# Moving the expert choices and the first rotation by one slot on VectorE

### What is the reference?

```python
x = x + attention(layernorm(x))        # q, k are rotated before the scores:
    # x_rot = stack((x0*c - x1*s, x0*s + x1*c), -1)
h = layernorm(x)
logits = h @ router_w + router_b                       # 8 experts
top_k_logits, expert_indices = top_k(logits, 2)        # the "choices"
expert_probs = softmax(top_k_logits)
pos = running count of each expert's tokens            # its slot in the expert's buffer
o = silu((h_e @ w_c_fc + b) * (h_e @ w_gate + b)) @ w_c_proj + b
x = x + sum over the two choices of expert_probs * o[expert, pos]
```

### What was edited?

For batches below the last, the choice of the first expert is issued in slot 0.7 rather than 1.1 and that of the second in 1.1 rather than 1.2, both ahead of the slot's maximum. The rotation of the first projection goes from 1.3 to 1.4, its addition from 1.4 to 1.5 and its split on GpSimd from 1.5 to 1.6. The start of the kernel (b = -1) keeps its order.

```diff
-                if (g, u) in ((0, 6), (1, 1), (1, 2)) and there(b, 2, 9):
-                    route(chain, b, ((0, 6), (1, 1), (1, 2)).index((g, u)))
+                choose_at = ((0, 6), (0, 7), (1, 1)) if b < BATCH else ((0, 6), (1, 1), (1, 2))
+                if (g, u) in choose_at and there(b, 2, 9):
+                    route(chain, b, choose_at.index((g, u)))
...
-                if (g, u) in ((1, 3), (1, 6), (2, 0), (2, 5)) and there(b, -1, 6):
-                    n = ((1, 3), (1, 6), (2, 0), (2, 5)).index((g, u))
+                turn_at = ((1, 3) if b < 0 else (1, 4), (1, 6), (2, 0), (2, 5))
+                if (g, u) in turn_at and there(b, -1, 6):
+                    n = turn_at.index((g, u))
...
-                if (g, u) in ((1, 4), (1, 7), (2, 1), (2, 7)) and there(b, -1, 6):
-                    n = ((1, 4), (1, 7), (2, 1), (2, 7)).index((g, u))
+                add_at = ((1, 4) if b < 0 else (1, 5), (1, 7), (2, 1), (2, 7))
+                if (g, u) in add_at and there(b, -1, 6):
+                    n = add_at.index((g, u))
...
-                if (g, u) in ((1, 5), (2, 0), (2, 2), (2, 7)) and not first and there(b, 0, 6):
-                    n = ((1, 5), (2, 0), (2, 2), (2, 7)).index((g, u))
+                if (g, u) in ((1, 6), (2, 0), (2, 2), (2, 7)) and not first and there(b, 0, 6):
+                    n = ((1, 6), (2, 0), (2, 2), (2, 7)).index((g, u))
```

### What did one profiled run look like?

One profiled execution on the slowest core, in us unless ns is written; L12 is line 12 of the kernel. 1 busy time (PEld: TensorE's weight loads), 2 busy tenths in 40 slices (PEclk: granted clock), 3 DMA queues, 4 the chain that ended last, 5 costly groups with the idle time before them and its releaser, 6 DMA issues. The chain is left out here.

```text
span 1215.1 us, 22765 instructions
## 1 busy us (share of the span) xinstructions
PE 1173.2 (97%) x8356; PEld 1005.5 (83%) x8356; DVE 731.6 (60%) x1560; ACT 479.7 (39%) x988; POOL 678.9 (56%) x948
## 2 busy tenths in 40 slices
PE   5899999999999999989999999999999999999997
PEld 4566767676767766688999999999999999999987
DVE  7887788888888877765333333343333333335866
ACT  2155555555555555643323333333333233333321
POOL 3434244545454540788655566676666555567773
PEclk9999999999999999999999999999999999999999
DMA  5986755555646553423122132211211221214645
GB/s 134 271 282 177 219 140 158 139 162 139 175 136 155 138 158 122 134 111 109 66 70 67 65 105 75 68 64 61 71 61 62 75 66 66 83 62 153 194 125 165
DMA packets 83678, 148.36 MB, mean 122 GB/s; under 512 B 9951, under 2 KB 61044, under 8 KB 79598
## 3 DMA queue, kind: packets, MB, share of 16 engines
q1 hardware_dynamic: 65664, 111.38, 31.4%
q0 software_dynamic: 7936, 26.34, 6.7%
q10 hardware_dynamic: 9968, 9.19, 2.4%
HBM read 93.57 MB, written 53.61 MB: 121 GB/s over the span
## 5 line engine op out<-in xcount | busy, mean ns | idle before, releaser
L1811 POOL TENSOR_TENSOR al<-hid,ah 128x384 fp32r<-128x384 f32 (+1 forms) x168 | 179.8, 1070 | 205.7 <-DVE ah L1658 205.7
L1622 ACT ACTIVATE fc<-ps,b_fc 128x384 f32<-128x384 f32 (+1 forms) x192 | 115.6, 602 | 441.4 <-PE ps L80 434.8
L1765 DVE SCALAR_TENSOR_TENSOR gated<-ps,b_gate,fc 128x384 f32<-128x384 f32 (+1 forms) x192 | 123.2, 642 | 211.6 <-PE ps L80 209.9
L922 DVE TENSOR_REDUCE mx<-ps 128x2 f32<-128x256 f32 (+3 forms) x256 | 205.7, 819 | 43.3 <-PE ps L491 41.8
L491 PE MATMUL ps<-kst,qst 65*128 65x384 f32 (+3 forms) x512 | 141.3, 357 | 3.3 <-DMA kst<-qk_parts 3.3
L675 ACT ACTIVATE probs<-ps 128x512 f32<-128x512 f32 (+1 forms) x256 | 123.0, 545 | 50.0 <-PE ps L509 49.4
L1752 DVE TENSOR_TENSOR o_sb<-ps,b_proj 128x256 f32<-128x256 f32 x80 | 33.9, 424 | 155.4 <-PE ps L80 144.9
L1585 ACT ACTIVATE hid<-gated 128x384 f32<-128x384 f32 (+1 forms) x192 | 102.7, 535 | 16.9 <-POOL al L1811 9.1
L667 ACT ACTIVATE probs<-ps 128x256 f32<-128x256 f32 (+1 forms) x128 | 62.6, 491 | 116.9 <-PE ps L503 116.1
L1071 POOL TENSOR_TENSOR rope_c<-qk_b,rope_table 128x512 f32<-128x512 f32 x32 | 44.6, 1394 | 108.1 <-ACT qk_b L704 88.9
L80 PE MATMUL ps<-xh,wg_hi 128*128 128x384 f32 (+1 forms) x384 | 103.3, 350 | 0.0
(11 more groups left out here) (214 smaller groups left out, 2496.3 us busy)
## 6 DMA issues: line engine op xcount, KB each, us to landing
qst<-qk_parts SPq DMA_DIRECT2D x62, 256.0 KB, 5.0
kst<-qk_parts SPq DMA_DIRECT2D x62, 256.0 KB, 5.4
qk_parts<-hilo SPq DMA_DIRECT2D x30, 512.0 KB, 4.1
slot_tokens<-zeros POOLq DMA_DIRECT2D x12, 816.0 KB, 6.6
rows<-slot_tokens SPq DMA_DIRECT2D x24, 384.0 KB, 4.7
slot_outputs<-o_sb SPq DMA_DIRECT2D x72, 128.0 KB, 1.7
raw<-in_wf SPq DMA_DIRECT2D x8, 1024.0 KB, 5.4
raw<-in_wg SPq DMA_DIRECT2D x8, 1024.0 KB, 7.3
```

The costliest lines, as they stand in the source:

```text
L922: V.reduce_max(mx[:, g % 2, 2 * pr:2 * pr + 2, i], both[:, :, 0:P * (i + 1)], AXX)\
L1622: A(fc[:, hc % 2, 0:width], ps[:, FC + hc % 2, 0:width], ACT.Identity, bias=b_fc[:, e, hc:hc + 1]).then_inc(fc_out, 1)
L1765: V.scalar_tensor_tensor(gated[:, hc % 2, 0:width], ps[:, GATE + hc % 2, 0:width], b_gate[:, e, hc:hc + 1], fc[:, hc % 2, 0:width], ALU.ad ...
L1811: G.tensor_tensor(al[:, at, 0:width], hid[:, hc % 2, 0:width], ah[:, at, 0:width].bitcast(F32), ALU.subtract).then_inc(al_done, 1)
```

### What were the times without the change?

| | |
|---|---|
| median of 3 runs | 1216.0 us (1214.4 to 1220.25) |
| the profiled execution's own time, its span | 1216.92 us, 1215.1 us |
| TensorE busy, granted clock | 1173.2 us, 0.994 |
| VectorE, ScalarE, GpSimd busy | 731.6, 479.7, 678.9 us |
| 330 to 390 us: TensorE, VectorE, ScalarE, GpSimd busy of 60 us | 59.58, 51.41, 31.93, 29.25 us |

### What did the forecast say?

The prediction took TensorE to bound the attention part, where the change acts. A loss of 4.8 us less 1.8 us given back made 3.0 us, or 1219.0 us, between 1214.0 and 1224.0 us.

### Faster or slower?

Slower: a run takes 0.83% more time than it did.

The change makes the kernel slower: 1228.2 us (median of 5 runs, 1227.3 to 1229.91) against 1217.7 us (5 runs, 1214.4 to 1220.73), a ratio of 1.0083 with a 95% interval of 1.0068 to 1.0099. In a second comparison, on another chip, it took 1226.3 us against 1219.0 us, 1.0059 (1.0039 to 1.0079). One run of the kernel before took 1609.4 us there at a granted clock of 0.657; it is left out of the ratios.

A forecast was written before the change was run, and what follows sets the result against it.

The forecast's parts named there:

- a collision, of the split with the next rotation: GpSimd's split, moved to slot 1.6, may collide with the next rotation and lengthen it; no size was given.
- the forecast's way to a kernel that is no slower: Slack ahead of slot 1.1 in other batches is nearer 1 us, the choice fits, waits removed give 1214.5 us.

### Why was the prediction wrong?

The prediction was 1219.0 us, 3.0 us above the 1216.0 us then measured for the kernel before, with 1224.0 us as its upper bound and within 0.5% as the likeliest outcome. Measured were 1228.2 us against 1217.7 us, and 1226.3 against 1219.0 us on another chip. The cause is two stalls of TensorE: 0.7 to 0.95 us ahead of slot 1.1 in six batches, where the choice (1.1 us) now delays a row maximum, and 1.0 us at slot 1.6 in four batches, where an addition of VectorE stands beside a product of GpSimd and a bank comes free late. The forecast had priced only the first. (Slot 1.6 is step 6 of head group 1 of a batch. The stretch of the batches is the time from slot 2.4 of batch 1 to slot 0.0 of batch 8, 365.6 us before and 373.4 us after.)

1. *The first choice, ahead of slot 0.7's maximum, makes TensorE stand 0.8 us ahead of slot 1.1, 4.8 us in six batches.* Right, and a little too large. The waits are 0.70 us in five batches and 0.95 us in the sixth, 4.4 us in all. With only the choices moved, the stretch of the batches is 4.8 us longer and the runs are 1.0055 (1.0036 to 1.0075) of the kernel before. With the choice put behind that maximum, the wait is gone and one of 0.45 us stands at the next projection.

2. *1.8 us come back, since VectorE has more room later.* This step failed. With only the choices moved, the waits of 0.25 us that the kernel before had ahead of slot 2.1 in four batches stood as before, so the delay gives nothing back. In the full change these four waits are gone, 1.0 us, but it is the moved rotation that removes them: they are gone with it alone. The sine multiplication ahead of the maximum that TensorE waits for there took 1.17 us beside GpSimd's split before, and 0.69 us once the rotation was moved; TensorE also came to it 1.0 us later, and the share of each was not separated.

3. *The moved rotation costs nothing: it reaches VectorE before the maximum of 1.6, which waits for TensorE anyway.* This step failed, and it is the main miss. The rotation took the addition, 0.68 us, with it to slot 1.5. There, in batches 3 to 6, GpSimd's cosine product of the second projection begins at just that moment, behind GpSimd's scatters (indirect DMAs that bring tokens to their experts), and the addition takes 2.1 us. In batch 2, where no scatter delays the product, it begins 0.7 us ahead of the addition, which then takes 1.14 us, and TensorE does not wait. The addition stands ahead of the position product, the VectorE operation that empties the bank of the counted positions, and TensorE waits 1.0 us for that bank in each of four batches. With only the rotation moved, those four waits, 4.0 us in all, are there, the 0.25 us ahead of slot 2.1 are not, and the kernel is 1.0030 (1.0018 to 1.0043) of the kernel before. The forecast named a collision, of the split with the next rotation, and gave it no price; the one that came was between two other instructions.

TensorE's waits then add up to 4.4 + 4.1 - 1.0 = 7.5 us, where the forecast had 4.8 - 1.8 = 3.0 us, and the stretch of the batches grew by 7.8 us. In the forecast's way to a kernel that is no slower, removing the 1.9 us of waits from 1216.0 us gives 1214.1 us and not the 1214.5 us stated; nothing hangs on it.

The cause of the second stall was tested twice. With GpSimd's product moved away the addition fell to 0.68 us, and the wait for the bank was gone; the product then hit the next multiplication (1.53 instead of 0.69 us), TensorE waited 0.62 us three slots later, and the time stayed at 1227.3 us. With the position product ahead of the addition the wait for the bank was gone as well, and 0.78 us came at slot 2.1; this kernel took 1225.4 us against 1226.3 us for the full change. So the loss is VectorE's time held up by GpSimd between slots 1.4 and 2.1, wherever TensorE first notices it. No run took the collision away altogether, so that its time would then come back is argued and not shown.

Together the parts give 4.8 and 2.5 us in the stretch of the batches, the full change 7.8 and, in its second trace, 7.9 us. The remaining 3.0 us of its first trace lie ahead of 122 us; in its second trace that part is 0.5 us. Whether some of them belong to the change was not settled.

### What carries over to other kernels?

An engine that is idle a seventh of the time (VectorE, 51.41 us busy of 60) can still have no room in a given slot: the room is what lies between the end of the last result that the bound engine needs and the moment at which it needs it (here 0.3 us against 1.1 us of moved work). Before an operation of VectorE with two inputs in SBUF is moved, lay GpSimd's timeline beside it: its duration at the old place (0.68 us) says nothing of the new one (2.1 us). And when a wait is taken away, look for it a few slots later before counting it as won.

### What did the runs show of the hardware?

**VectorE and GpSimd shut each other out.** An addition or multiplication of VectorE with both inputs in SBUF, 128x512, takes 0.68 us, and up to 2.1 us beside a product of GpSimd on such tiles. It then ends 0.55 us after GpSimd's instruction, also where it is recorded as starting 0.2 to 0.3 us ahead of it: GpSimd's product to 351.52 and the addition to 352.07 in the changed kernel, 350.70 and 351.25 with the position product first. The other way round, GpSimd's cosine product took 1.72 us instead of 1.3 in the kernel before, where VectorE's multiplication still ran (345.53 to 346.70, the product from 346.11). Single maxima of VectorE, which read PSUM, kept about 0.95 and 1.22 us in every trace. GpSimd's scatters did not lengthen VectorE's work: a sine multiplication took 0.69 us at 348.32 with a scatter from 347.96 in the changed kernel, and with GpSimd's product moved away the addition took 0.68 us at 350.85 with a scatter from 350.09. So it is the product and not the scatter before it that held up the addition. A scatter can itself be held up: the one recorded 0.26 us behind the start of an addition took 1.26 us, where others took 0.97 us:

```profile
340.06 0.68 DVE L948 TENSOR_TENSOR rope_s<-rope_c,rope_s 128x512 f32<-128x512 f32 x1
340.32 1.26 POOL L1103 DMA_INDIRECT slot_tokens<-hn,put_at  x1 [0.30 <-issue]
```

The Trainium skill, page "SBUF — State Buffer", section "Who interferes with whom", states that an instruction of VectorE with two SBUF inputs contends with a GpSimd instruction that reads SBUF, as an exclusive lock. The blocking agrees with these rows. The same page of the Trainium skill lets the one that issues first win; by the recorded starts that does not hold here, since the addition is recorded at 349.95 and GpSimd's product at 350.22 us and it is the addition that stood. The addition is also recorded 0.09 us ahead of the end of the maximum before it (349.08 to 350.04), so a recorded start need not be the moment at which an instruction gets at its tiles.

**The start varies by itself.** Ahead of the first change in the order of the instructions, from 31 to 48 us, the granted clock is 1.00 before (first row) and 0.80 in the first trace of the full change (second row), that is, for a part of this time the lower of the two levels, 1.2 GHz. The columns are the window and its length, then busy time and instructions of TensorE, its weight load, VectorE, ScalarE and GpSimd, the granted clock, the DMA share and GB/s:

```profile
31.00:48.00 17.00, 12.36 (x70) 6.93 (x69) 14.30 (x27) 1.82 (x3) 4.99 (x17) 1.00 0.91 274
```

```profile
31.00:48.00 17.00, 12.05 (x54) 6.50 (x53) 12.64 (x25) 1.52 (x3) 5.24 (x17) 0.80 0.91 267
```

In this stretch TensorE waited 3.32 us for the first load of keys, up to 34.77 us, against 1.87 us before. In the second trace of the same kernel the clock was 1.00, the first wait for that load 1.56 us, and the part up to slot 2.4 of batch 1 was 2.5 us shorter. The clock is not all of it: with only the choices moved it was 1.00 as well and the wait 1.87 us, and the part was still 2.2 us longer than before, with a second wait of 1.76 us for keys up to 46.85 us. A difference of 3 us between two single traces of this kernel is therefore no evidence; the stretch between two shared points is.
